# A four-layer gated graph network on one core: sums cleared on DVE, table copies reordered, separate loads, a smaller last node block

## The chip, the cores and the metric

The kernel runs on one NeuronCore of a Trainium2 chip. The metric is the device time of one execution in microseconds. Five engines work beside each other, each with its own in-order queue: PE (matrix products, into PSUM), DVE and ACT (elementwise work), POOL (here mainly the gathers by index) and SP (which only issues DMAs). They meet through semaphores.

## The reference, cut to what matters

A graph of 3125 nodes and 53125 edges (sorted by destination) passes through three dense stages and then through four gated layers, the part that the change touches. For one gated layer, with `h` per node and `e` per edge:

```python
new  = e @ C + (h @ D)[dst] + (h @ E)[src] + biases        # per edge
sig  = sigmoid(new)
num  = segment_sum(sig * (h @ B + b)[src], dst)
den  = segment_sum(sig, dst)
h    = h + relu(batch_norm(h @ A + a + num / (den + 1e-6))) # per node
e    = e + relu(batch_norm(new))                            # per edge
```

After the last layer the result is the network's input of this part plus `h` (a residual).

## The kernel before, in words

Nodes lie in columns: `k.x` and `k.h` are 128 features by 3136 node columns (3125 and padding, 49 windows of 64). Edges come in 104 groups of 512 (`G`), four groups (`U`, slots `u`) to a round, 26 rounds (`R`). `gates_with_nodes` is one gated layer.

POOL (`gather_rounds`) issues four indirect DMAs a group from the table `t256` (two values per source node). The first 16 use `k.src` directly; later ones wait for DVE's copy of the next indices (L907) and for the group four before to be gated. SP loads, per group, edges (`load_edges`: `e_in`, and one or two earlier `new`) and twice the 64 destination rows of the group's window (`load_window`, L2717), all counted on one semaphore per slot, `s_load`. DVE makes the one-hot of destinations (`scatter.hot`, L950); PE turns it (`turn`) and ACT copies it (`turned`). PE's `edge_terms` (L2850, L2853) multiplies window rows and edges into `ps_new`; DVE adds the gathered rows (`new`, L3009); ACT takes the sigmoid (L2804); DVE multiplies by the gathered second half (`gated`, L3013) and takes statistics of `new` (L2985, gathered round by round at L2988). PE's `sums` (L969) adds `gated` and `sig` by destination window into PSUM, and DVE adds them to `k.acc` (`scatter.add`, L996), two groups later.

Three rounds behind (`LAG`), `NodeTiles` finishes 128 node columns a round: `add_eps` (L2602), `invert` (L2606), `lift` (L2611), `multiply` (L2617), then `add_own` (L2623), which adds PE's own-node product (`product`, L2596) that `sums` makes in the same PSUM bank, and `count` (L2628). 23 blocks (`EARLY`) are done so; the last 192 columns (`REST`) follow the last group. Then DVE aggregates the node statistics (L3063), ACT takes the root (L2816), DVE makes scale and shift (L3065 to L3068). Eight pieces (`PIECES`) follow: ACT relu (L2819), DVE addition to `k.h` (L3076), PE products of the next layer's table (L2480), copied in turns by DVE (L2496) and ACT (L2500) and stored by SP (`NextTable`). PE runs `BUSY` fill products (L2935) before the table. POOL clears `k.acc` with one memset (L2704) once the last block is multiplied; in the last layer it adds `h` to `x` in seven chunks instead (L2701). Last, DVE aggregates the edge statistics (L3081), and a root and four small steps make the edges' scale and shift, used by the next layer's relu (`relu_of`, L2777).

A layer after the first starts with `DstTerms`: PE makes destination rows of all nodes (L2550), DVE adds the bias (L2557), SP stores them (L2566) and reads windows back once the first store has landed. PE, ACT and DVE go through the first groups in a written order: in layer 1 (`embeds`) PE's embedding product of a group's edges (`embed`, L2863) stands between destination products, and `edge_terms` of the first group stands behind the staging of all destination rows.

## Time and profile before

| | us |
|---|---|
| median of 3 runs | 3404.75 |
| lowest and highest | 3399.16, 3405.02 |
| the profiled execution | 3401.78 |
| its span | 3399.8 |

One execution was profiled. Its time lies 1.98 us over its span (first to last instruction). Busy times of engines are sums over the whole span; most of it is loops in which several engines overlap, so a busy share says little about any one stretch. Instructions are named by line, operation and tiles; tiles of the gated layers begin with `g_in`. All times in the rows are microseconds from the span's start unless said otherwise.

### The profile page before, as it was taken

What the parts mean: (1) busy time and instruction counts of PE and PEld (TensorE: products, weight loads), DVE (VectorE), ACT (ScalarE), POOL (GpSimd) and SP (SyncE); (2) the same over time, 40 slices, a digit from 0 to 9 for tenths busy, and PEclk for the clock granted to TensorE, in tenths of its full rate; (3) what the DMA queues carried; (4) which work ended last, traced back from release to release, by engine and by line L of the source; (5) the groups of instructions that cost most, each with busy time, mean ns of one, the idle gap of its engine ahead of it and who ended that gap; (6) DMA issues with size and microseconds to landing.
All of it is one profiled execution on the core that took longest, in us unless ns stands there. A gap on an engine that the chain in (4) does not pass through costs nothing. (4 is left out here: it accounts for less than half of the span.)

```text
span 3399.8 us, 76450 instructions
## 1 busy us (share of the span) xinstructions
PE 2920.9 (86%) x19355; PEld 2466.7 (73%) x19355; DVE 2273.9 (67%) x5342; ACT 1612.5 (47%) x2824; POOL 2229.4 (66%) x2176
## 2 busy tenths in 40 slices
PE   4888888699996888888799999988888887887875
PEld 3776766344455888887688888778888877887875
DVE  6999988573334566665577777657677766676766
ACT  4777777686652222232344444434343334444443
POOL 5777777233214777776577777567777756777775
PEclk9999999799997999998899999989899988889897
DMA  3444443000004767775799999688888858877874
GB/s 124 123 123 122 119 122 112 6 1 0 10 28 146 220 215 217 216 217 155 255 327 317 322 321 320 228 260 266 257 262 267 257 180 280 262 260 259 262 256 153
DMA packets 432239, 666.79 MB, mean 196 GB/s; under 512 B 70790, under 2 KB 206152, under 8 KB 431897
## 3 DMA queue, kind: packets, MB, share of 16 engines
q1 hardware_dynamic: 338970, 420.30, 36.4%
q0 software_dynamic: 93184, 245.50, 25.2%
q8 instruction: 37, 0.61, 0.1%
q14 instruction: 48, 0.39, 0.0%
HBM read 533.99 MB, written 131.53 MB: 196 GB/s over the span
## 5 line engine op out<-in xcount | busy, mean ns | idle before, releaser
L2642 POOL DMA_INDIRECT g_in_rows<-t,g_in_idx x1600 | 1593.5, 996 | 510.2 <-issue 430.1
L2804 ACT ACTIVATE g_in_sig<-g_in_new 128x512 f32<-128x512 f32 x416 | 262.5, 631 | 1184.8 <-DVE g_in_new L3009 1176.3
L2850 PE MATMUL g_in_new<-g_in_dst_rows,g_in_onehot_t 128*128 128x256 f32 x1664 | 545.7, 411 | 112.9 <-ACT g_in_onehot_t L2786 91.6
L1511 POOL DMA_INDIRECT e_in_rows<-t,all_src x416 | 420.6, 1011 | 128.0 <-issue 125.6
L3009 DVE TENSOR_TENSOR g_in_new<-g_in_new,g_in_rows 128x512 f32<-128x512 f32 x416 | 285.5, 686 | 272.0 <-DMA g_in_rows<-t,g_in_idx 248.0
L969 PE MATMUL g_in_sum<-g_in_onehot,g_in_sig 128*128 128x64 f32 x3328 | 452.3, 280 | 0.0
L2853 PEld LDWEIGHTS g_in_new<-all_mats,g_in_e 128*128 128x128 f32 x2496 | 403.8, 204 | 39.1
L969 PE MATMUL g_in_sum<-g_in_onehot,g_in_gated 128*128 128x64 f32 x3328 | 430.3, 274 | 0.0
L969 PEld LDWEIGHTS g_in_sum<-g_in_onehot,g_in_gated 128*128 128x128 f32 x3328 | 419.5, 198 | 0.0
L969 PEld LDWEIGHTS g_in_sum<-g_in_onehot,g_in_sig 128*128 128x128 f32 x3328 | 417.5, 197 | 0.0
L2853 PE MATMUL g_in_new<-all_mats,g_in_e 128*128 128x128 f32 x2496 | 403.7, 287 | 0.0
L2850 PEld LDWEIGHTS g_in_new<-g_in_dst_rows,g_in_onehot_t 128*128 128x128 f32 x1664 | 274.4, 202 | 171.6 <-issue 108.4
L3013 DVE TENSOR_TENSOR g_in_gated<-g_in_sig,g_in_rows 128x512 f32<-128x512 f32 x416 | 290.4, 698 | 97.4 <-ACT g_in_sig L2804 84.4
L2777 ACT ACTIVATE g_in_relu<-g_in_new_in,layers_in_shift_edge,layers_in_scale_edge 128x512 f32<-128x512 f32 x416 | 323.3, 801 | 56.1 <-DMA g_in_dst_rows<-t_dst 55.5
L950 DVE TENSOR_TENSOR g_in_onehot<-all_place,all_iota 128x256 f32<-128x256 f32 x416 | 176.3, 425 | 239.0 <-PE g_in_sum L969 234.2
L2883 PE MATMUL g_in_t<-all_ident,g_in_new 128*128 128x128 f32 x1248 | 197.8, 282 | 132.2 <-DVE g_in_new L3009 131.7
L2042 POOL CAST e_in_moving<-counts_in_counts 128x1024 f32<-128x1024 uint8 (+1 forms) x49 | 89.2, 1821 | 289.3 <-PE e_in_sum L2056 241.2
L2883 PEld LDWEIGHTS g_in_t<-all_ident,g_in_new 128*128 128x128 f32 x1248 | 143.3, 144 | 153.0 <-DVE g_in_new L3009 129.6
L1770 ACT ACTIVATE counts_in_counts<-e_in_count 128x350 f32 x416 | 192.9, 464 | 129.2 <-PE e_in_count L1824 124.0
L2030 ACT ACTIVATE e_in_moving<-counts_in_counts 128x1024 f32<-128x1024 uint8 (+3 forms) x119 | 203.7, 1734 | 59.8 <-PE e_in_sum L2056 58.2
L2810 ACT ACTIVATE g_in_new_t<-g_in_t 128x512 f32<-128x512 f32 x312 | 184.0, 590 | 94.5 <-PE g_in_t L2883 80.1
L2985 DVE BATCH_NORM_STATS2 g_in_stat<-g_in_new_t 128x6 f32<-128x512 f32 x312 | 213.5, 684 | 0.0
(259 smaller groups left out, 4904.4 us busy)
## 6 DMA issues: line engine op xcount, KB each, us to landing
g_in_new_in<-new SPq DMA_DIRECT2D x416, 256.0 KB
new<-g_in_new_t SPq DMA_DIRECT2D x312, 256.0 KB
g_in_e_in<-in_attr_t SPq DMA_DIRECT2D x208, 256.0 KB
g_in_e_in<-e SPq DMA_DIRECT2D x208, 256.0 KB
e_in_attr<-in_attr SPq DMA_DIRECT2D x104, 256.0 KB
g_in_dst_rows<-t_dst SPq DMA_DIRECT2D x832, 32.0 KB
e<-g_in_e SPq DMA_DIRECT2D x104, 256.0 KB
g_in_rows<-t,g_in_idx POOLq DMA_INDIRECT x1600
```

Of the source, the lines that this page charges most:

```text
L969: last = pe.matmul(ps[:, a * W:(a + 1) * W], tile, self.onehot[:, slot, q, :], start=n == 0, stop=n == len(tiles) - 1)
L1511: pool.indirect_dma_start(out=rows[:, u, q, :], out_offset=None, in_=table, in_offset=bass.IndirectOffsetOnAxis(ap=k.src[:, g * T + q:g * ...
L2030: act.activation(self.moving[:, n % self.SLOTS, 0:of, 0:size(c)], part, ACT.Copy).then_inc(self.s_by_scalar, 1)
L2642: pool.indirect_dma_start(out=rows[:, u, q, :], out_offset=None, in_=table, in_offset=bass.IndirectOffsetOnAxis(ap=source, axis=0)).then_i ...
L2777: last = act.activation(out[:, j.two, :], values[:, j.slot, :], ACT.Relu, bias=k.shift_edge[:, l:l + 1], scale=k.scale_edge[:, l:l + 1])
L2804: act.activation(sig[:, j.two], new[:, j.two], ACT.Sigmoid).then_inc(s_sig, 1)
L2850: pe.matmul(ps_new[j.two][:, 2 * n * P:2 * (n + 1) * P], onehot_t[:, j.two, n * P:(n + 1) * P], dst_rows[:, j.slot, :], start=True, stop=F ...
L2853: last = pe.matmul(ps_new[j.two][:, q * P:(q + 1) * P], e[:, j.slot, q * P:(q + 1) * P], wC, start=False, stop=q == 2 * n + 1)
L2883: last = pe.transpose(ps_t[j.two][:, q * P:(q + 1) * P], new[:, j.two, q, :], k.ident[:])
L2985: dve.bn_stats(stat4[:, j.slot, :], new_t[:, j.slot, 0:ELAST if j.last else GE]).then_inc(s_bn, 1)
L3009: dve.tensor_tensor(new[:, j.two], edge_terms, rows[:, u, :, 0:P], ALU.add).then_inc(s_new, 1)
L3013: dve.tensor_tensor(gated[:, j.two], sig[:, j.two], rows[:, u, :, P:2 * P], ALU.mult).then_inc(s_gated, 1)
```

## The change

The sums `k.acc` are no longer cleared at once by POOL: as soon as a node block is multiplied, DVE clears its columns (`clear`; in the last layer it adds `h` to `x` there, 23 blocks in the loop and two at the end). POOL does nothing but gather. The remaining columns are split: block 23 (128 columns) is finished after the sums of group 102, and only 64 columns (`REST`) wait for the last group. Their own-node product goes to `ps_new[0]` (`last_product`), ahead of the last sums; inside the loop the own-node product stands ahead of the wait for `gated`. In the last group the two outstanding additions and the own-node step stand ahead of `gated`. Window rows get their own semaphores (`s_win`), for which only `edge_terms` waits; the second group's edges are loaded behind the first group's window. `edge_terms` of the first group no longer waits for all staging. The addition to `h` runs one piece ahead of the table copies on DVE. Edge scale and shift are made at the start of the next layer. There are 4 fill products for 6. A new test sends a graph whose last group doesn't start in the last window to the general branch.

```diff
-BUSY = 6
+BUSY = 4
-REST = NP - EARLY * P
+REST = NP - (EARLY + 1) * P
@@ prepare
+            dve.tensor_scalar(early_end[:], first[:, G - 1:G], float(NP - W), None, ALU.is_lt)
+            then(dve.tensor_tensor(late_any[:], late_any[:], early_end[:], ALU.max))
@@ NodeTiles
+    def last_product(self, pe, bank):
+        pe.matmul(bank[:, 0:P + REST], mat(self.k, LAYER_MATS + 5 * self.layer + 3), self.k.h[:, EARLY * P:NP], start=True, stop=True).then_inc(self.s_own, 1)
+    def clear(self, dve, at):
+        n = at.stop - at.start if isinstance(at, slice) else P
+        dve.tensor_scalar(self.k.acc[:, :, at], self.k.ones[:, 0:n].unsqueeze(1).broadcast_to([P, 2, n]), 0.0, None, ALU.mult)
+    def add_last_own(self, dve, i, at, n, bank):
+        dve.wait_ge(self.s_own, 1)
+        self.finish(dve, i, at, n, bank[:, at.start - EARLY * P:at.stop - EARLY * P])
@@ POOL
-            if final:
-                for c in range(NCH):
-                    pool.tensor_tensor(chunk(k.x, c), chunk(k.x, c), chunk(k.h, c), ALU.add).then_inc(s_xh, 1)
-            else:
-                pool.wait_ge(nodes.s_part, EARLY + 1)
-                pool.memset(k.acc[:], 0.0)
@@ SP: load_window
-                                 k.dram["t_dst"][bass.ds(window, W), :]).then_inc(s_load[j.slot], 16)
+                                 k.dram["t_dst"][bass.ds(window, W), :]).then_inc(s_win[j.slot], 16)
...
                 dst.store(sp, 0)
-                load_edges(At(0, 1))
                 sp.wait_ge(dst.s_first, 16)
                 load_window(At(0, 0))
+                load_edges(At(0, 1))
                 load_window(At(0, 1))
@@ ACT
+            if layer:
+                act.activation(std[:, 1:2], k.edge_moments[:, 1:2], ACT.Sqrt, bias=k.ln_eps[:]).then_inc(s_edge_std, 1)
+            act.activation(loaded[:], k.ln_eps[:], ACT.Sigmoid)
+            if layer:
+                act.wait_ge(s_edge_terms, 1)
+            turned(At(0, 0))
+            relu_of(At(0, 0))
+            turned(At(0, 1))
+            relu_of(At(0, 1))
             relu_of(At(0, 2))
@@ PE: edge_terms, sums, start, end
                 pe.wait_ge(s_oht, j.g + 1)
+                pe.wait_ge(s_win[j.slot], 32 * (j.round + 1))
                 pe.wait_ge(s_load[j.slot], 16 * loads * (j.round + 1))
...
-                pe.wait_ge(s_gated, j.g + 1)
-                pe.wait_ge(scatter.s_oh, j.g + 1)
                 wait(pe, scatter.s_acc, j.g - 1)
                 if own is not None:
                     nodes.product(pe, j.two, own, n)
+                pe.wait_ge(s_gated, j.g + 1)
+                pe.wait_ge(scatter.s_oh, j.g + 1)
...
+            edge_terms(At(0, 0))
+            if dst is not None:
                 pe.wait_ge(dst.s_staged, NCH)
                 pe.wait_ge(dst.s_bias, 1)
-            edge_terms(At(0, 0))
...
-            sums(At(R - 1, U - 1), slice(EARLY * P, NP), REST)
+            pe.wait_ge(s_new, G - 1)
+            nodes.last_product(pe, ps_new[0])
+            sums(At(R - 1, U - 1))
@@ DVE: start, node_work, last group, end
+            scatter.hot(dve, At(0, 0))
+            scatter.hot(dve, At(0, 1))
+            if layer:
+                dve.wait_ge(s_edge_std, 1)
+                then(dve.reciprocal(std[:, 1:2], std[:, 1:2]))
...
             dve.memset(dst_rows[0:W, :, P:2 * P], 0.0).then_inc(s_blank, 1)
             dve.memset(dst_rows[W:P, :, 0:P], 0.0).then_inc(s_blank, 1)
...
                 if u == 3:
                     nodes.multiply(dve, i, P)
+                    cleared(nodes.columns(i))
+            def cleared(at):
+                if final:
+                    dve.tensor_tensor(k.x[:, at], k.x[:, at], k.h[:, at], ALU.add).then_inc(s_xh, 1)
+                else:
+                    nodes.clear(dve, at)
...
+                if j.last:
+                    scatter.add(dve, At(r, u, -2))
+                    nodes.add_own(dve, EARLY - 1, nodes.columns(EARLY - 1), P, At(r, u, -1))
+                    scatter.add(dve, At(r, u, -1))
                 dve.wait_ge(s_sig, j.g + 1)
...
+            full = slice(EARLY * P, (EARLY + 1) * P)
+            nodes.add_eps(dve, EARLY, full, P, G - 1)
...
+            nodes.add_last_own(dve, EARLY, full, P, ps_new[0])
+            nodes.count(dve, EARLY, full)
             scatter.add(dve, At(R - 1, U - 1))
...
+            dve.bn_aggr(moments[:], nodes.stats[:]).then_inc(s_mom, 1)
+            cleared(full)
+            cleared(rest)
...
+            counted(At(R - 1, U - 2))
             counted(At(R - 1, U - 1))
...
-                    if i >= 1:
-                        table.vector(dve, 2 * (i - 1))
+                    if i >= 2:
+                        table.vector(dve, 2 * (i - 2))
             if not final:
+                table.vector(dve, TILE_PAIRS - 1)
                 dve.wait_ge(s_stat, R)
-                dve.bn_aggr(moments[:, 1, :], k.stats[:]).then_inc(s_mom, 1)
...
+                dve.bn_aggr(k.edge_moments[:], k.stats[:])
```

## Rows read from the trace of the kernel before

**Rows 1.** The page's costliest groups: count, busy us, mean ns, idle before and releaser.

```profile
L2642 POOL DMA_INDIRECT g_in_rows<-t,g_in_idx x1600 | 1593.5, 996 | 510.2 <-issue 430.1
```

**Rows 2.** Busy time by stretch, inside layer 1: PE, PEld, DVE, ACT, POOL, PEclk, DMA, GB/s.

```profile
1760.00:1860.00 100.00, 100.00 (x717) 88.83 (x716) 75.13 (x174) 44.22 (x80) 75.05 (x78) 1.00 0.96 319
```

**Rows 3.** Order of time, end of layer 2: start, us, engine, line, operation, [idle before].

```profile
2774.06 0.69 DVE L3009 TENSOR_TENSOR g_in_new<-g_in_new,g_in_rows 128x512 f32<-128x512 f32 x1 [3.20 <-DMA g_in_rows<-t,g_in_idx]
...
2775.45 0.69 DVE L3013 TENSOR_TENSOR g_in_gated<-g_in_sig,g_in_rows 128x512 f32<-128x512 f32 x1 [0.70 <-ACT g_in_sig L2804]
...
2776.69 0.98 PE L2596 MATMUL g_in_sum<-all_x_and_h,all_mats 128*128 128x192 f32 x2 [1.23 <-DVE gated_in_acc L996]
...
2781.11 0.29 DVE L996 TENSOR_TENSOR gated_in_acc<-gated_in_acc,g_in_sum 128x128 f32 x1 [3.32 <-PE g_in_sum L969]
...
2783.84 5.32 POOL L2704 MEMSET gated_in_acc<- 128x6272 f32 x1 [13.15 <-DVE g_in_node_part L2617]
...
2784.72 0.80 DVE L3063 BATCH_NORM_AGGREGATE g_in_moments<-g_in_node_stats 128x2 f32<-128x144 f32 x1
...
2787.15 2.05 DVE L2988 TENSOR_SCALAR layers_in_stats<-g_in_stat 128x24 f32<-128x24 f32 x1
...
2789.37 1.97 PE L2480 MATMUL g_in_new<-all_mats,all_x_and_h 128*128 128x256 f32 x8 [0.77 <-DVE all_x_and_h L3076]
...
2791.85 1.99 PE L2480 MATMUL g_in_t<-all_mats,all_x_and_h 128*128 128x256 f32 x8 [0.52 <-DVE all_x_and_h L3076]
...
2804.97 2.95 DVE L3081 BATCH_NORM_AGGREGATE g_in_moments<-layers_in_stats 128x2 f32<-128x624 f32 x1
...
2808.87 0.16 DVE L3087 TENSOR_TENSOR layers_in_shift_edge<-all_cols,layers_in_shift_edge 128x1 f32<-128x1 f32 x1
...
2810.08 1.61 PE L2538 MATMUL g_in_new<-layers_in_layer_rows,all_ones 1*128 1x128 f32 x6 [5.49 <-PEq L139]
```

**Rows 4.** Groups by line and shape, the four layers: count, busy us, mean ns, idle.

```profile
L2606 DVE RECIPROCAL g_in_node_near<-g_in_node_near 128x128 f32<-128x128 f32 x83 | 78.4, 945 | 0.0
...
L2602 DVE TENSOR_SCALAR g_in_node_near<-gated_in_acc 128x128 f32 x76 | 17.4, 228 | 0.0
...
L2606 DVE RECIPROCAL g_in_node_near<-g_in_node_near 128x192 f32<-128x192 f32 x4 | 5.4, 1352 | 0.1
```

**Rows 5.** Order of time, end of layer 1, DVE.

```profile
2184.77 0.33 DVE L2623 SCALAR_TENSOR_TENSOR all_x_rows<-g_in_sum,all_cols,g_in_node_part 128x128 f32<-128x128 f32 x1
...
2187.02 0.29 DVE L996 TENSOR_TENSOR gated_in_acc<-gated_in_acc,g_in_sum 128x128 f32 x1 [1.30 <-PE g_in_sum L969]
```

**Rows 6.** Order of time, end of layer 3.

```profile
3367.22 8.10 POOL L2701 TENSOR_TENSOR all_x_and_h<-all_x_and_h 128x512 f32<-128x512 f32 x7
...
3371.29 3.85 DVE L3013 TENSOR_TENSOR g_in_gated<-g_in_sig,g_in_rows 128x512 f32<-128x512 f32 x1 [0.69 <-ACT g_in_sig L2804]
...
3379.91 0.29 DVE L996 TENSOR_TENSOR gated_in_acc<-gated_in_acc,g_in_sum 128x128 f32 x1 [3.87 <-PE g_in_sum L969]
```

**Rows 7.** POOL's waits in layers 1, 2, 3: us in total, times, longest.

```profile
POOL g_in_rows L2642 <- DVE g_in_idx L907: 20.7, 42, 8.2
...
POOL g_in_rows L2642 <- DVE g_in_idx L907: 26.5, 68, 3.8
...
POOL g_in_rows L2642 <- DVE g_in_idx L907: 19.2, 39, 3.9
```

**Rows 8.** Order of time, starts of layers 1 and 2.

```profile
1644.72 2.08 PE L2863 MATMUL g_in_emb<-g_in_e_in,all_mats 128*128 128x512 f32 x2 [7.82 <-DMA g_in_dst_rows<-t_dst]
...
2242.41 0.81 ACT L2777 ACTIVATE g_in_relu<-g_in_new_in,layers_in_shift_edge,layers_in_scale_edge 128x512 f32<-128x512 f32 x1 [5.95 <-DMA g_in_dst_rows<-t_dst]
```

**Rows 9.** The chain that ended last, start of layer 3: start, us, what.

```profile
2832.29 4.61 DMA g_in_dst_rows<-t_dst
```

**Rows 10.** Order of time inside layer 0: one gather and DVE beside it.

```profile
1240.04 0.69 DVE L3013 TENSOR_TENSOR g_in_gated<-g_in_sig,g_in_rows 128x512 f32<-128x512 f32 x1 [0.70 <-ACT g_in_sig L2804]
...
1240.14 1.41 POOL L2642 DMA_INDIRECT g_in_rows<-t,g_in_idx  x1 [0.30 <-issue]
```

More of the change, by code:

```diff
@@ L3014, in step @@
                 next_idx(dve, k, idx, s_idx, At(r, u, U))
+                if j.last:
+                    return
                 done = At(r, u, -scatter.behind)
[L3016 to L3019 removed]
                 counted(At(r, u, -1))
```

89 lines of the change are left out of this document (37 added, 52 removed).

## The prediction, made before the change was run

> **What bounds the kernel now.** The page's slices and the busy time by stage come first. They show four gated layers in the last two thirds of the span (the last from 2810.08 [rows 3] to 3399.8), each a long loop of 104 groups between a short start and a short end. The page's list of costliest groups names the loop's bound. 1600 recorded gathers keep POOL busy 996 ns each, with 430.1 us of issue time between them [rows 1]. That is (1593.5 + 430.1) / 1600 = 1.27 us a gather, and 416 gathers make 526 us of each layer. Nothing in the change shortens a gather. Layer 1 has a second bound: PE is busy 100.00 of 100 us there, and the DMA engines 0.96 [rows 2]. So the change can win only where POOL stands still: at a layer's end, where every engine works through a chain on DVE, PE and ACT [rows 3 to 6], and at a layer's start, where POOL has issued its 16 early gathers and waits for the first groups [rows 7 to 9]. For these I read the order of time of both stretches, instruction by instruction, and then POOL's waits.
>
> **1. End of layers 0 and 2, down to the first table product [rows 3, 4].** Layer 2 stands for both.
> *Own product ahead.* The last gated product ends at 2775.45 + 0.69 = 2776.14. The own-node product starts only at 2776.69, after an addition of sums, and ends at 2777.67; the 16 sum products follow. After the change it runs while the sigmoid does. Of these 1.53 us I keep 0.1 for the hand-over and 0.2 because the product's modelled end overlaps the first sum. The two additions and the own-node step that now stand ahead of the gated product fit mostly into its 0.70 us wait; I take an overshoot of 0.25. Gain 0.95, between 0.4 and 1.4.
> *64 nodes left.* From the last addition (2781.11) to the aggregate (2784.72) six DVE steps on 192 columns take 3.61. The reciprocal takes 1.352 for 192 columns and 0.945 for 128, so 0.54 for 64: 0.81 less. The other five lose 128 columns at about 1 ns each: 0.64 less. Gain 1.45. The same six steps for the other 128 columns, about 3.61 - 0.41 - 0.3 = 2.9, now lie beside the sum products (2777.67 to 2781.0, 3.4), so they cost nothing while PE takes that long.
> *Clears behind the aggregate.* Two clears (0.3 and 0.2) run while ACT takes a square root; they end about 0.15 after it. Loss 0.15.
> *No memset on POOL.* POOL's memset runs from 2783.84 to 2789.16. DVE's 24-column scale, issued at 2787.15, takes 2.05 and ends with it; the first table products start at 2789.37. Without it the scale takes about 0.2: 1.85 less. The statistics of one more group (0.69) move in front of it, and the addition to h, so far hidden behind the stall, shows its 0.42. Gain 0.75, between 0.3 and 1.2.
> Sum 0.95 + 1.45 - 0.15 + 0.75 = 3.0.
>
> **2. Table and edge statistics, layers 0 to 2 [rows 3].** Chunks of table products start 2.48 apart (2789.37, 2791.85) for 1.99 of products, because each addition to h waits behind the copy before it. With the addition one piece ahead, what is late next is ACT: copy, then relu, then the addition, beside two chunks of products. I take 2.1 a chunk, six intervals: 2.4 gained (2.0, PE's own pace, would give 3.0). The aggregate over the edge statistics starts at 2804.97 and takes 2.95; the root and four small steps behind it end at 2809.03, and the next layer starts at 2810.08. Root and steps move to the next layer's start, where ACT and DVE wait for loads anyway: 1.1 gained. The last store must then land within those 2.95 us; if not, up to 0.7 of this is lost. Fewer fill products (4 for 6): if PE's clock then falls to its lower level, the first chunk takes up to 1.97 longer, in two layers.
> Layers 0 and 2: 3.0 + 2.4 + 1.1 = 6.5 each.
>
> **3. End of layer 1 [rows 5].** PE lags there. The own-node step of group 102 is at 2184.77, because its sums have just ended. It now stands ahead of the last gated product, which so starts near 2185.5 and ends near 2186.2. The 2.9 us of the 128-column steps follow: the last addition comes near 2189.1 instead of 2187.02. These 2.1 lost eat the 1.45 + 0.75 - 0.15 gained. I take 0 here and 3.5 for the table. Layers 0 to 2 together 16.5.
>
> **4. End of layer 3 [rows 6].** POOL's seven additions of x and h (8.10) stop a gated product for 3.85 instead of 0.69: 3.16 come back. Own product and overshoot: 0.8. Fewer columns 1.45, less 0.1 for two small additions: 5.3 us. POOL's queue holds nothing behind its additions or memset.
>
> **5. Starts of layers 1 to 3 [rows 7 to 9].** POOL waited for DVE's indices 20.7 us in 42 waits, 26.5 in 68, 19.2 in 39. At 0.30 each as the usual hand-over, 8.1, 6.1 and 7.5 us are real waits, all at the starts. They can be won at most, 21.7 together; at least nothing. In layer 1 PE stood 7.82 us because its embedding product waited for destination rows, and the other destination products were queued behind it [rows 8]. With its own semaphore it waits only for edges loaded at the layer's begin. But SP now loads the second group's edges behind the first window's, so the second embedding product waits instead, with destination products, and the relu on ACT, queued behind: an estimated 1.6. Gain 6.2. In layers 2 and 3 the relu of the fourth group waits (5.95 in layer 2) for a load whose last part, the window, is issued behind the edges and lands 4.61 later [rows 8, 9]. The edges alone land earlier, but SP still issues six stores ahead of them. I take a little over half of each wait: 3.3 and 2.5. Sum 12.0. The edge scale and shift are now made first (about 0.8 on DVE, a root on ACT); the relu, and PE behind it, wait for them, but the edges land later than that.
>
> **6. What is added.** Per layer 23 rounds get one DVE step: a clear of 256 columns (layers 0 to 2) or an addition of 128. The nearest row is a 128-column step of 228 ns [rows 4]; a clear should take between that and twice that, 0.3. DVE waits for gathers or sums at this place, so its own time is hidden; if the cover goes, 92 x 0.3 = 28 us are on the path. What is not hidden is POOL: a gather that starts while DVE multiplies two tensors in SBUF took 1.41 instead of 0.95, and ended after DVE's 1240.73 [rows 10]. A 0.3 us step meets the start of a gather in one case of four (0.3 of 1.27) and holds it 0.15: 0.04 each, 92 x 0.04 = 3.5 us. Below: nothing. Above: 14, if they meet it at every other round. The test of the last window in the preparation costs two tiny steps, 0.2.
> The Trainium skill, page "SBUF — State Buffer", section "Who interferes with whom", speaks against this step: a DVE `tensor_scalar` can take both shared ports, and then GpSimd cannot write descriptors until it ends, while `tensor_tensor` is said not to stop them. The trace agrees that scale and memset exclude each other [rows 3], and differs on the two-tensor product, which did hold a gather [rows 10].
>
> **Sum.** 16.5 + 5.3 + 12.0 - 3.7 = 30.1 us. The profiled execution took 3401.78 us (span 3399.8), which leaves 3371.7. It lies 3.0 under the median of the runs, 3404.75, which leaves 3374.7. Forecast 3374.
>
> **Rivals.**
> *The starts don't move* (0.18). SP's queue decides, since the second group's edges and the stores are as late as before; then 12.0 is missing: 3386. For it: six stores and a DVE chain stand ahead of the fourth group's load. Against: PE's 7.82 is put down to destination rows alone.
> *POOL never waits at the starts* (0.08): 21.7 for 12.0, and 3.5 not paid: 3361.
> *Each clear holds a gather for its full length* (0.07): 92 x 0.3 = 28 for 3.5: 3398, no change. This is what the skill's rule would make of it, if every clear met a gather. For it: POOL is never idle in the loop. Against: 83 reciprocals and 76 scales sit in the same places, and the loop's gathers still average 996 ns.
> *Slower: the steps hold POOL and wait for it as well* (0.04). The stalled scale shows DVE waiting for POOL [rows 3]. The place is the fourth group of each of 92 rounds; the price must be over (30.1 + 3.5) / 92 = 0.37 us a round before the kernel is slower. At 0.46, the most that the held gather lost, it is 42 us: 3413.
> *It doesn't do what it says* (0.01): the new test sends the program to its general branch, far slower.
>
> **How the numbers follow.** The forecast with all parts has 0.62, around 3374. Without the starts 3386, with holds of 14 us 3385, with both 3396; the other way 3361. I leave a little outside and take 3358 to 3394. A change of 0.2% (6.8 us) is about what a measurement of this kernel can tell. Faster: 0.62 + 0.18 + 0.08 = 0.88. Same 0.07. Slower 0.05.
>
> **What would show it.** Gathers should still average about 1.0 us. The scale should take 0.2, the last gated product of layer 3 0.69, table chunks should start 2.1 apart, the next layer about 4.0 after the last copy. POOL's waits for indices should fall to about 10 us in all beyond their hand-overs. The forecast is wrong if gathers grow longer in the loop, if POOL waits as long at the starts, or if the last addition of layers 0 and 2 isn't 1 us nearer to the last gated product.

## The result, and the profile after

The changed kernel takes 3386.89 us (median of 7 executions, 3380.28 to 3388.67), the kernel before 3404.75 beside it. The ratio is 0.9944, with a 95% interval of 0.9926 to 0.9962: 13 to 25 us faster, about 19. The profiled execution took 3380.82 us, its span 3377.2, which is 22.6 less than the span before.

The forecast was 3374 (3358 to 3394, faster with 0.88). The direction and the range hold, but the middle of the range is 13 us away. Of the 30.1 us of its sum the two profiled executions show 21.0 (3401.78 to 3380.82), and they lie at the layers' ends. The 12.0 us that were to come from the starts did not come; the rival "the starts don't move", with a chance of 0.18, had given 3386.

Where the 22.6 us lie, from POOL's first and last gather of each layer in the two traces ("loop" is first gather to the end of the last one, "gap" from there to the next layer's first gather):

| stretch | before | after | difference | forecast |
|---|---|---|---|---|
| span's start to the first gather of layer 0 | 1056.75 | 1059.63 | +2.9 | +0.2 |
| layer 0: loop, gap | 535.37, 41.33 | 535.92, 33.44 | +0.6, -7.9 | 0, -6.5 |
| layer 1: loop, gap | 539.86, 44.23 | 537.57, 41.44 | -2.3, -2.8 | -6.2, -3.5 |
| layer 2: loop, gap | 553.15, 39.99 | 557.27, 35.01 | +4.1, -5.0 | -3.3, -6.5 |
| layer 3: loop, rest of the span | 556.52, 32.6 | 551.12, 25.8 | -5.4, -6.8 | -2.5, -5.3 |

The four ends (gaps and rest) gave 22.5 us where the forecast had 21.8, and 20.2 to 25.0 in the eight later profiles that have the same ends (the changed kernel once more and the runs on starts below). The agreement of the sums is better than that of their parts: by layer the four miss the forecast by +1.4, -0.7, -1.5 and +1.5. (The forecast's 3.5 us for held gathers would lie in the loops and isn't in the column.) The loops differ by several us from one execution of the same kernel to the next: the changed kernel run once more had 557.19 in layer 3 where this trace has 551.12, and the first gather of layer 0 came between 1057.24 and 1064.85 in the 13 profiled executions with the changed code. So the +2.9 of the first row, the +4.1 and the -5.4 are not read as effects. (All 13 lie behind the 1056.75 of the one profile before; whether something in front of the layers did become longer stays open.)

The gathers, from the page's costliest groups of the changed kernel (count, busy us, mean ns, idle before), answer to [rows 1]: the same 996 ns.

```profile
L2661 POOL DMA_INDIRECT g_in_rows<-t,g_in_idx x1600 | 1592.9, 996 | 508.7 <-issue 439.8
```

The end of layer 2 in order of time, changed kernel, answers to [rows 3]:

```profile
2770.26 0.49 PE L2625 MATMUL g_in_new<-all_x_and_h,all_mats 128*128 128x192 f32 x2
...
2771.03 0.68 DVE L3053 TENSOR_TENSOR g_in_gated<-g_in_sig,g_in_rows 128x512 f32<-128x512 f32 x1
...
2774.90 0.29 DVE L999 TENSOR_TENSOR gated_in_acc<-gated_in_acc,g_in_sum 128x128 f32 x1 [0.52 <-issue]
...
2775.45 0.55 DVE L2610 RECIPROCAL g_in_node_near<-g_in_node_near 128x64 f32<-128x64 f32 x1
...
2777.11 0.83 DVE L3098 BATCH_NORM_AGGREGATE g_in_moments<-g_in_node_stats 128x2 f32<-128x150 f32 x1
...
2780.16 0.18 DVE L3016 TENSOR_SCALAR layers_in_stats<-g_in_stat 128x24 f32<-128x24 f32 x1
...
2780.81 2.82 PE L2483 MATMUL g_in_new<-all_mats,all_x_and_h 128*128 128x256 f32 x8 [3.54 <-DVE all_x_and_h L3114]
...
2783.43 2.76 PE L2483 MATMUL g_in_t<-all_mats,all_x_and_h 128*128 128x256 f32 x8
...
2795.36 2.95 DVE L3120 BATCH_NORM_AGGREGATE layers_in_edge_moments<-layers_in_stats 128x2 f32<-128x624 f32 x1
```

The own product stands ahead of the gated product. From the gated product to the last addition it is 3.87 us (5.66 before), from there to the aggregate 2.21 (3.61), the 24-column scale takes 0.18 (2.05). The first two chunks of the table took 2.82 and 2.76 here, partly at PE's lower clock (last section), unlike in layer 0, whose first chunks show the pace that the new order allows:

```profile
1611.22 1.97 PE L2483 MATMUL g_in_new<-all_mats,all_x_and_h 128*128 128x256 f32 x8 [1.29 <-DVE all_x_and_h L3114]
1613.02 1.89 PE L2483 MATMUL g_in_t<-all_mats,all_x_and_h 128*128 128x256 f32 x8
1615.30 1.99 PE L2483 MATMUL g_in_new<-all_mats,all_x_and_h 128*128 128x256 f32 x8 [0.39 <-DVE all_x_and_h L3114]
```

They start 1.80 and 2.28 apart, and the seven chunks 1.97 apart on average; before, it was 2.48 at first [rows 3] and 2.43 on average.

Ends of layers 1 and 3, answering to [rows 5] and [rows 6]: own-node step, gated product and last addition of layer 1, then gated product and last addition of layer 3.

```profile
2177.66 0.35 DVE L2642 SCALAR_TENSOR_TENSOR all_x_rows<-g_in_sum,all_cols,g_in_node_part 128x128 f32<-128x128 f32 x1 [1.63 <-PE g_in_sum L972]
...
2178.67 0.69 DVE L3053 TENSOR_TENSOR g_in_gated<-g_in_sig,g_in_rows 128x512 f32<-128x512 f32 x1
...
2182.54 0.29 DVE L999 TENSOR_TENSOR gated_in_acc<-gated_in_acc,g_in_sum 128x128 f32 x1 [0.52 <-issue]
...
3356.04 0.69 DVE L3053 TENSOR_TENSOR g_in_gated<-g_in_sig,g_in_rows 128x512 f32<-128x512 f32 x1
...
3360.61 0.29 DVE L999 TENSOR_TENSOR gated_in_acc<-gated_in_acc,g_in_sum 128x128 f32 x1 [1.21 <-PE g_in_sum L972]
```

In layer 1 DVE's own-node step waits 1.63 us for PE's sums, and the gated product is queued behind it. In layer 3 the gated product takes 0.69 instead of 3.85.

POOL's waits in layers 1, 2 and 3 of the changed kernel (us in total, times, longest), answering to [rows 7]:

```profile
POOL g_in_rows L2661 <- DVE g_in_idx L910: 12.4, 23, 5.2
...
POOL g_in_rows L2661 <- DVE g_in_idx L910: 21.1, 49, 3.8
...
POOL g_in_rows L2661 <- DVE g_in_idx L910: 21.4, 44, 3.6
```

Less 0.30 a wait, as the forecast counted, these are 5.5, 6.4 and 8.2 us, 20.1 in all; it was 21.7. The starts of layers 1 and 2 say why (order of time, answering to [rows 8]; SPq rows are issues of SP):

```profile
1642.35 2.08 PE L2874 MATMUL g_in_emb<-g_in_e_in,all_mats 128*128 128x512 f32 x2 [5.11 <-DMA g_in_new_in<-new]
...
2222.78 4.04 SPq L2569 DMA_DIRECT2D t_dst<-g_in_dst_stage  x5
2226.86 1.19 SPq L2572 DMA_DIRECT2D t_dst<-g_in_dst_stage  x1
2228.09 0.91 SPq L2724 DMA_DIRECT2D g_in_e_in<-e  x1
...
2233.25 0.81 ACT L2791 ACTIVATE g_in_relu<-g_in_new_in,layers_in_shift_edge,layers_in_scale_edge 128x512 f32<-128x512 f32 x1 [7.40 <-DMA g_in_new_in<-new]
...
2236.92 0.94 POOL L2661 DMA_INDIRECT g_in_rows<-t,g_in_idx  x1 [3.79 <-DVE g_in_idx L910]
```

The 7.82 us of PE's first embedding product are gone, and the second one now waits 5.11, for the edges that the change put behind the first window. In layer 2 the relu of the fourth group no longer waits for a window, but 7.40 us for its edges: SP issues six stores for 5.2 us ahead of them. The wait has changed its name and did not get shorter (5.95 before).

### The profile page after: what moved, and what is told of

The parts are those of the page before. It is cut to its first block and busy times, and to the rows that moved or that the text cites. A ratio compares the mean times of both kernels' runs of the same rounds, so it can differ in the third digit from the quotient of the medians.

```text
span 3377.2 us, 76786 instructions
## 1 busy us (share of the span) xinstructions
PE 2929.9 (87%) x19343; PEld 2477.9 (73%) x19343; DVE 2291.5 (68%) x5468; ACT 1611.6 (48%) x2828; POOL 2206.0 (65%) x2166
```

## The experiments

Theory: all of the gain is at the ends, and the starts are set by SP's in-order queue, where each load that stands behind a wait becomes the next late one. Rivals: the starts did bring their 12 us and the clears in the loop took them back; or the first groups' own pace on PE, DVE and ACT sets the starts. Times, ratios with their 95% intervals, and POOL's waits in layers 1, 2, 3, less the usual 0.30 us each. Each ratio is to the kernel before measured beside it (3402.44 to 3405.45), so kernels are better compared by ratio than by time:

| kernel | us | ratio (interval) | waits |
|---|---|---|---|
| kernel before | 3404.75 | | 8.1, 6.1, 7.5 |
| changed | 3386.89 | 0.9944 (0.9926 to 0.9962) | 5.5, 6.4, 8.2 |
| changed, once more | 3382.37 | 0.9937 (0.9917 to 0.9957) | 7.2, 7.1, 7.7 |
| starts as before | 3383.26 | 0.9926 (0.9909 to 0.9942) | 8.1, 6.0, 8.4 |
| second group's edges first | 3381.58 | 0.9929 (0.9913 to 0.9946) | 5.8, 5.3, 7.5 |
| fourth group's edges first | 3387.08 | 0.9946 (0.9929 to 0.9963) | 5.1, 5.9, 7.9 |
| both | 3380.90 | 0.9924 (0.9907 to 0.9941) | 5.5, 5.0, 7.3 |
| fifth and sixth too | 3372.99 | 0.9905 (0.9881 to 0.9928) | 5.2, 2.2, 2.7 |
| ACT's order too | 3374.36 | 0.9911 (0.9888 to 0.9935) | 5.1, 0.8, 4.9 |
| kept edges too | 3373.15 | 0.9912 (0.9892 to 0.9931) | 2.9, 3.1, 7.3 |
| kept edges, gated ahead | 3369.48 | 0.9903 (0.9884 to 0.9923) | 2.9, 4.9, 6.1 |
| gated ahead alone | 3381.58 | 0.9934 (0.9911 to 0.9958) | 4.4, 6.9, 8.1 |
| clears back on POOL | 3392.24 | 0.9967 (0.9952 to 0.9982) | 4.8, 7.2, 11.1 |
| six fill products | 3380.32 | 0.9935 (0.9915 to 0.9954) | 6.1, 7.0, 10.9 |

**The starts as before, all else as changed.**

```diff
-    k.dram["t_dst"][bass.ds(window, W), :]).then_inc(s_win[j.slot], 16)
+    k.dram["t_dst"][bass.ds(window, W), :]).then_inc(s_load[j.slot], 16)
-loads = 1 + len(since)
+loads = 3 + len(since)
-pe.wait_ge(s_win[j.slot], 32 * (j.round + 1))
 ... (in words)
 SP:  load_edges(At(0, 0)); dst.store(sp, 0)
+     load_edges(At(0, 1))
      sp.wait_ge(dst.s_first, 16); load_window(At(0, 0))
-     load_edges(At(0, 1))
 PE:  edge_terms(At(0, 0)) behind the wait for staging; ACT's first copies and relus in their old order
```

> The changed kernel with the layers' starts alone put back as they were before: windows on the same semaphores as the edges, edges of the second group ahead of the wait for the first store, first edge terms behind the staging, ACT's old order. Theory (SP's order decides when the edges land, so separate semaphores only moved the wait from windows to edges): POOL's real waits in layers 1 to 3 stay near 20 us (19.7 in the changed kernel, 21.2 before), and the time is that of the changed kernel within 4 us, 3387 to 3391. Rival (the starts did bring the 12 us of the forecast and something else ate a gain of the same size in the loop): real waits as now or up to 8 longer, and a time near 3399.

DVE's order at the start, with the edge scale and shift made there, stays as changed. Measured 3383.26, ratio 0.9926: below the 3387 to 3391 expected, not slower than the changed kernel, with waits of 22.5 us. So the part of the change that deals with the starts is worth nothing that shows in the time; no 12 us had been won and lost again.

**One move at a time in SP's order.** The second group's edges ahead of the wait for the first store:

```diff
 dst.store(sp, 0)
+load_edges(At(0, 1))
 sp.wait_ge(dst.s_first, 16)
 load_window(At(0, 0))
-load_edges(At(0, 1))
```

> The changed kernel with one move undone: the second group's edges are loaded ahead of the wait for the first store of destination rows, as before the change, and no longer behind the first window. Theory (the edges' place in SP's queue is what the start of layer 1 now waits for): PE's wait ahead of the second embedding product falls from 5.11 us to under 1, POOL's wait in layer 1 from 5.21 to 0.3 to 2; layers 2 and 3 keep waits of about 6 and 8 us in all because the fourth group's edges are no earlier; the time falls by 3 to 5 us to about 3383. Rival (the eight destination products at PE's lower clock, or DVE's staging, set the start): PE's wait is replaced by one for products, POOL's wait stays over 4, time 3387.

PE's wait ahead of the second embedding product in layer 1 fell from 5.11 to 1.53 us, and those 1.53 are for a step of DVE. But the product of the fourth group then waited 6.94 for edges, and POOL's waits in layer 1 stayed: 4.80 and 1.54 us, the longer one 4.9 us later in the layer than in the changed kernel. The load does set PE's wait, and moving it pays nothing that shows by itself. The expected 3383 for the time agrees with the 3381.58, but layer 1 isn't where it is from.

The fourth group's edges and window ahead of the six stores:

```diff
+load_edges(At(0, 3))
+load_window(At(0, 3))
 for c in range(1, NCH):
     dst.store(sp, c)
-load_edges(At(0, 3))
-load_window(At(0, 3))
```

> The changed kernel with the edges and the window of the fourth group issued ahead of the six stores of destination rows, which come last now; the second group's edges stay where the change put them. Theory: in layer 2 the relu of the fourth group no longer waits 7.40 us (5 us of issue lie ahead of its load no more), POOL's real waits in layers 2 and 3 fall from 14.3 to 5 or less, layer 1 keeps its 5.2; time 8 to 10 us below the changed kernel, near 3378. Rival (DMA transfers share the engines with the 16 early gathers and can't land earlier, or DVE's and PE's chain through the first groups is the bound): the relu waits as long or the next wait takes its place, real waits in layers 2 and 3 over 11, time 3385 or more.

The relu of the fourth group in layer 2 waited 1.22 instead of 7.40 us, as expected; the next relu, the fifth group's, waited 8.78:

```profile
2230.21 0.81 ACT L2791 ACTIVATE g_in_relu<-g_in_new_in,layers_in_shift_edge,layers_in_scale_edge 128x512 f32<-128x512 f32 x1 [1.22 <-DMA g_in_new_in<-new]
...
2241.08 0.81 ACT L2791 ACTIVATE g_in_relu<-g_in_new_in,layers_in_shift_edge,layers_in_scale_edge 128x512 f32<-128x512 f32 x1 [8.78 <-DMA g_in_new_in<-new]
```

POOL's waits stayed at 5.9 and 7.9, the time at 3387.08 (3378 was expected). The theory's figure was missed by its own logic: further down SP's queue another load of edges was as late.

Both moves:

> Both moves of SP's order at once: second group's edges ahead of the wait for the first store, fourth group's edges and window ahead of the other six stores. Theory: the two gains add, real waits of POOL in layers 1 to 3 fall from 19.7 to 7 or less, time 12 to 14 us below the changed kernel, 3373 to 3375, which is what the forecast had wanted of the starts. Rival (loads compete with each other and with the early gathers): what one start wins another loses, waits over 14, time over 3381.

17.8 us of waits (7 or less were expected) and 3380.90 (3373 to 3375): missed as well. Layer 2 of this kernel, SP's issues and ACT:

```profile
2228.27 0.95 SPq L2572 DMA_DIRECT2D t_dst<-g_in_dst_stage  x1
2232.46 0.36 SPq L2724 DMA_DIRECT2D g_in_e_in<-e  x1
...
2236.70 0.81 ACT L2791 ACTIVATE g_in_relu<-g_in_new_in,layers_in_shift_edge,layers_in_scale_edge 128x512 f32<-128x512 f32 x1 [8.96 <-DMA g_in_new_in<-new]
```

The last store is issued by 2229.22, and SP issues nothing until 2232.46: it stands at its wait for all six stores, and the fifth group's edges, which have nothing to do with them, are queued behind it.

**The third station.** Edges of the fifth group ahead of the stores, of the sixth ahead of the wait for them:

```diff
 (both moves, and)
+load_edges(At(1, 0))
 for c in range(1, NCH):
     dst.store(sp, c)
+load_edges(At(1, 1))
 sp.wait_ge(dst.s_rest, 16 * (NCH - 1))
 ...
-load_edges(ahead)
+if dst is None or not isinstance(r, int) or r or u >= 2:
+    load_edges(ahead)
 load_window(ahead)
```

> The SP order of the run with both moves, and two more loads moved: the edges of the fifth and sixth group (round 1, slots 0 and 1) no longer stand behind the wait for all stores of destination rows; the fifth's go ahead of the six stores, the sixth's right behind them, and only the windows of these groups wait. Theory (each load in SP's queue that stands behind a wait becomes the next late one; with both earlier moves it was the fifth group's, whose relu waited 8.96 us in layer 2 and 9.02 in layer 1): that wait falls under 3 us, POOL's real waits in layers 2 and 3 fall from 11.9 in that run to 5 or less, time 6 to 10 us below it, 3371 to 3375. Rival (the sum of waits is set by the pace of the first groups on PE, DVE and ACT, which is why four orders all gave 17 to 20 us): the sum stays at 15 or more and the time at 3379 to 3383.

The relu of the fifth group in layer 2 waits 2.26 us (8.96), POOL's waits in layers 2 and 3 are 2.2 and 2.7, and the time is 3372.99, ratio 0.9905: 7.9 us below the run with both moves, where 6 to 10 were expected. The interval of this one ratio still touches those of the kernels above. What makes the gain sure is that three more kernels below keep this order. In each of the two comparisons that also hold the start of the changed kernel, the mean with this order is lower: 3373.6 (this and the next kernel) for 3381.6 (gated ahead alone), and 3372.7 (both kernels with kept edges) for 3382.0 (changed once more, six fills), 8 and 9 us with an uncertainty of 4 to 5. The waits agree: 10.1 to 13.9 us in all four, 17.8 or more in every other kernel. The third move without the first two was not run; the fourth group's relu, which ACT makes ahead of the fifth's, would still stand at its 7.40 us there.

The fifth group's relu in layer 2, and POOL's waits in layers 1 to 3 of this kernel:

```profile
2232.81 0.81 ACT L2794 ACTIVATE g_in_relu<-g_in_new_in,layers_in_shift_edge,layers_in_scale_edge 128x512 f32<-128x512 f32 x1 [2.26 <-DMA g_in_new_in<-new]
```

```profile
POOL g_in_rows L2661 <- DVE g_in_idx L910: 12.4, 24, 5.4
...
POOL g_in_rows L2661 <- DVE g_in_idx L910: 21.4, 64, 1.7
...
POOL g_in_rows L2661 <- DVE g_in_idx L910: 16.2, 45, 2.3
```

**ACT's order in the first round**, on top of that:

```diff
-relu_of(At(r, u, 3))
+first = isinstance(r, int) and r == 0
+if not first:
+    relu_of(At(r, u, 3))
 (copies of the step)
+if first:
+    relu_of(At(r, u, 3))
```

> The run before this one, and in the first round of each layer ACT makes a group's relu (three groups ahead) behind the copies of its step and not ahead of them, so that a late load of edges holds only the relu. Theory (SP's order decides): 0 to 3 us below the run before, POOL's real waits in layers 1 to 3 at most 6 in all. Rival (ACT's in-order queue is what turns one late load into a late group): a step of over 5 us below the run before.

3374.36 and 10.8 us of waits, where at most 6 were expected: no difference that can be told from none. The step of over 5 us that the rival wanted did not come, so ACT's queue was not the cause.

**The station left in layer 1.** There the waits had stayed at 5.2. SP and DVE of the run with the fifth and sixth group's edges:

```profile
1660.41 1.15 SPq L2731 DMA_DIRECT2D g_in_dst_rows<-t_dst  x2
1661.61 0.58 SPq L2765 DMA_DIRECT2D e<-g_in_e  x1
...
1664.00 0.75 DVE L2970 SCALAR_TENSOR_TENSOR g_in_e<-g_in_emb,all_cols,g_in_relu 128x512 f32<-128x512 f32 x1 [7.26 <-DMA e<-g_in_e]
```

DVE may write the fifth group's edges only when the first group's, in the same slot, are stored, and that store stands behind a window, which stands behind the wait for all stores. So two stores were moved ahead of it:

```diff
 load_edges(At(1, 1))
+for u in range(2 if keeps else 0):
+    keep(At(0, u))
 sp.wait_ge(dst.s_rest, 16 * (NCH - 1))
```

> The run with the edges of the fifth and sixth group moved, and in layer 1 two stores more: the kept edge values of the first two groups go out ahead of the wait for all stores of destination rows. In that run DVE's edge step of the fifth group in layer 1 waited 7.26 us for the first of these stores, which stood behind the fifth group's window. Theory (whatever stands behind a wait in SP's queue becomes the next late one, and layer 1 is bound by PE afterwards, so that a start won there is kept): this wait goes, POOL's real waits in layer 1 fall from 5.2 to 2 or less, the tenth gated product of layer 1 moves from 74.4 us behind the first gather to 70 to 72, and its last addition from 553.6 to 549 to 551; time 2 to 4 us below that run, 3368 to 3371. Rival (layer 1 has a pace that no start can change): the wait goes but the tenth gated product stays at 74, time as there.

The wait fell from 7.26 to 5.37 us only, POOL's in layer 1 from 5.2 to 2.9 (2 or less expected). The tenth group after the first is gated 72.0 us behind the first gather (74.5), the last addition comes 552.0 behind it (553.6), and 72.5 and 551.1 in the next kernel with the same start: in part as expected. The time, 3373.15 where 3368 to 3371 were expected, shows nothing of it; layer 3 had 7.3 us of waits in this profile, with the same code that had 2.7 in the run with the fifth and sixth edges. The trace shows what still holds the store: SP issues it at 1653.84, with no idle time ahead of it, but behind the six stores of destination rows and the sixth group's edges, which it issues from 1645.95 on; DVE's step follows at 1659.01.

**The last group's order.** The gated product ahead of the own-node step, alone and with the last kernel:

```diff
 if j.last:
     scatter.add(dve, At(r, u, -2))
-    nodes.add_own(dve, EARLY - 1, nodes.columns(EARLY - 1), P, At(r, u, -1))
-    scatter.add(dve, At(r, u, -1))
 (gated product, next indices)
 if j.last:
+    nodes.add_own(dve, EARLY - 1, nodes.columns(EARLY - 1), P, At(r, u, -1))
+    scatter.add(dve, At(r, u, -1))
     return
```

> The changed kernel, with the last group's gated product put back ahead of the own-node step of group 102 and the addition of its sums; only the earlier addition stays ahead of it. Theory (the last gated product of layer 1 stands 12.1 us behind the last gather instead of 9.8 because that own-node step waits for sums on PE): 12.1 falls to 9.6 to 10.5 in layer 1 and 5.8 to about 4.8 in layer 2; a part of it is given back before the last addition, since DVE makes the two steps later; 0.3 to 1.2 us a layer, time 1 to 4 us below the changed kernel. Rival (PE is simply later in layer 1, whatever DVE's order): 12.1 stays within 0.5.

> The run before this one together with the last group's gated product ahead of the own-node step. Theory: the two gains add, another 1 to 3 us less, 3366 to 3369. Rival: what the gated product wins DVE's 128-column steps give back behind it; no difference.

Alone, the end of layer 1 shows the step behind the gated product:

```profile
2174.88 0.69 DVE L3051 TENSOR_TENSOR g_in_gated<-g_in_sig,g_in_rows 128x512 f32<-128x512 f32 x1 [0.34 <-ACT g_in_sig L2817]
2176.17 0.35 DVE L2642 SCALAR_TENSOR_TENSOR all_x_rows<-g_in_sum,all_cols,g_in_node_part 128x128 f32<-128x128 f32 x1 [0.60 <-PE g_in_sum L972]
...
2180.44 0.29 DVE L999 TENSOR_TENSOR gated_in_acc<-gated_in_acc,g_in_sum 128x128 f32 x1 [0.52 <-issue]
```

The gated product stands 10.3 us behind the last gather instead of 12.1, as the theory had it, but the last addition comes 5.56 behind the gated product instead of 3.87. PE bounds layer 1, so its end is better measured from a gated product well before it: from the 101st to the last addition it is 18.66 us here (18.65 with kept edges), 19.25 to 19.27 in all eleven other profiles of changed code, and 16.98 before the change. So 0.6 of the 2.3 us lost come back. From the own-node step on, DVE's 128-column steps run to that addition with no wait for another engine; they, more than the gated product, set this end. In layers 0 and 2 the last addition comes 8.9 and 8.5 us behind the last gather, but 10.5 and 9.3 with kept edges, and 9.3 to 11.4 and 8.9 to 10.3 in the profiles with the other order, so no gain can be read there. With 3381.58 and 3369.48 both runs lie near where 1 to 4 us less were expected, inside what a comparison can't separate. The last one, 0.9903 (0.9884 to 0.9923), has the lowest median of all, about 13 us below the changed kernel beside it (3382.37).

The changed kernel in that same comparison:

> The changed kernel itself once more, beside the others of this comparison and on the same chip. Both theories: 3380 to 3390 us, POOL's real waits in layers 1 to 3 at 18 to 21 us, first gather of layer 0 at 1058 to 1065, as in the runs before.

As expected, but for waits of 22.0 us, 1 above the range given. Its profiled span is 11.2 us longer than that of the first profile, with the same code; a single loop of a single profile therefore shows no effect of a few us.

**Clears and additions back on POOL**, all else as changed:

```diff
 gather_rounds(pool, ...)
+if final:
+    for c in range(NCH):
+        pool.tensor_tensor(chunk(k.x, c), chunk(k.x, c), chunk(k.h, c), ALU.add).then_inc(s_xh, 1)
+else:
+    pool.wait_ge(nodes.s_part, EARLY + 2)
+    pool.memset(k.acc[:], 0.0)
 ... (DVE, the first in each round)
-cleared(nodes.columns(i))
-cleared(full)
-cleared(rest)
```

> The changed kernel without the clears and the additions of x and h in DVE's rounds: POOL's memset (layers 0 to 2) and POOL's seven additions (layer 3) at the layers' ends are back. Theory (the DVE steps in the loop are free, and the ends pay for POOL): the loops keep their lengths within 3 us and gathers their mean of 996 ns; layers 0 to 2 pay 1 to 2 us each for a 24-column scale or an addition to h that waits for the memset, layer 3 pays 2 to 4 for a stopped gated product; time 5 to 10 us above the changed kernel, 3392 to 3397. Rival (clears in the loop hold gathers, 3.5 us by the forecast, up to 28): the loops get 3.5 us shorter or more, and the time is that of the changed kernel or less, at most 3388.

3392.24, ratio 0.9967 (0.9952 to 0.9982). The gathers of this kernel (costliest groups), and the last gated product of its layer 3 (order of time):

```profile
L2661 POOL DMA_INDIRECT g_in_rows<-t,g_in_idx x1600 | 1592.1, 995 | 511.6 <-issue 434.3
```

```profile
3362.26 3.28 DVE L3058 TENSOR_TENSOR g_in_gated<-g_in_sig,g_in_rows 128x512 f32<-128x512 f32 x1
```

Without the 92 DVE steps the gathers are as long (995 ns), and the loops are 535.18, 537.21, 552.52 and 558.65 us: none is shorter by more than the executions differ. The tables of layers 0 to 2 start 1.2 us later behind the first relu (2.94 for 1.73), and layer 3's last addition comes 2.6 later. That is 6.2 us at the ends for POOL's work there, against nothing that shows for the same work on DVE in the loop.

**Six fill products instead of four:**

```diff
-BUSY = 4
+BUSY = 6
```

> The changed kernel with six fill products instead of four ahead of the first table products, as before the change. Theory (with four PE's clock is lower at times when the table starts: its first chunk took 1.97 us in layer 0 but 2.8 to 3.8 in layer 1 and up to 3.1 in layer 2): the first chunk of layers 1 and 2 takes 1.97 to 2.5, 0 to 3 us less in all. Rival (the clock there depends on what PE did before the fill products; before the change, with six, layer 1's first chunk took 3.61 as well): layer 1 stays over 2.8, time as the changed kernel within 3 us.

Layer 1's first table chunk took 1.97 us, and layer 2's too:

```profile
2187.36 1.97 PE L2483 MATMUL g_in_new<-all_mats,all_x_and_h 128*128 128x256 f32 x8 [1.82 <-DVE all_x_and_h L3114]
```

With four it took 3.35 in the changed kernel's layer 1, after PE had stood idle for 3.54 us since the last fill product; with six it stood idle for 1.82. Layer 2 proves less, since its first chunk took 1.97 in ten of the twelve profiles with four as well. What differs between those twelve profiles is how long the fill products themselves took. The fill products of layers 0 and 1, changed kernel, then of layers 1 and 2 before:

```profile
1604.97 4.96 PE L2949 MATMUL g_in_oh<-all_mats 128*128 128x512 f32 x8
...
2181.26 3.65 PE L2949 MATMUL g_in_oh<-all_mats 128*128 128x512 f32 x8
...
2186.72 5.37 PE L2935 MATMUL g_in_oh<-all_mats 128*128 128x512 f32 x12
...
2780.77 7.83 PE L2935 MATMUL g_in_oh<-all_mats 128*128 128x512 f32 x12
```

Layer 1 keeps PE busy almost to its end. There the granted clock over the fill products was 1.00, the four (eight matmuls) were done in 3.65 us, and PE stood idle until the table. In layer 0 it was 0.74, they took 4.96 us and reached nearer to the table. In all thirteen cases of 3.65 us the table's first chunk was slow, in all 23 cases of 4.70 to 6.23 us it took 1.97, layer 1 of the run with ACT's order (5.35 us) among them. Before the change, also with six, layer 1's took 5.37 us at a clock of 1.00, PE was idle for 3.18 and the chunk took 3.61; the memset held the table up in every layer there, and in layers 0 and 2 the fill products took 7.64 and 7.83 us at 0.70 and 0.68 and nearly reached it. So the rival has its part: what PE did before decides how much time a given number of fill products covers. The theory holds so far as the fill products must reach near the table's start. The price is on the other side, since in layer 0 PE was still at its fill products and the table started 0.6 later. The time, 3380.32, can't be told from that of the changed kernel beside it.

## Why the prediction was right, and where it was not

*1. Ends of layers 0 and 2, 3.0 each: 4.4 and 3.1.* In layer 2 the gated product came 1.0 us later behind the last gather (an overshoot of 0.25 was taken) and the last addition 1.8 nearer to it: 0.8 for 0.95. The 64 nodes gave 1.40 for 1.45, the clears behind the aggregate cost 0.03 for 0.15, the memset's absence gave 1.0 for 0.75. What the prediction named as a sign against it, a last addition less than 1 us nearer to the gated product, did not come (1.1 and 1.8 nearer). But the way from the last gather to the last addition, 11.8 and 10.4 us before, is 9.3 to 11.4 in layer 0 and 8.9 to 10.3 in layer 2 over the eleven profiles that keep this order of steps, so of the 4.4 and 3.1 only the 2.3 behind the last addition are steady.

*2. Table and edge statistics, 3.5 a layer: 3.5, 2.7 and 1.8.* Chunks start 1.97 apart on average in layer 0, not 2.1: 2.7 for 2.4 (six intervals of 0.38 make 2.3 of it). The next layer's first gather comes 4.9 us behind the aggregate over the edges (5.7): 0.8 for 1.1. In layer 2 the lower clock of the first chunks took 1.7 of it back, which is the risk that the prediction had named and not counted; the run with six fill products tells when it comes. In layer 1 the first chunk was slow before the change too (3.61); there the table gave 2.3 and the stretch behind the aggregate 0.4.

*3. End of layer 1, 0 down to the table: 0.1.* From the last gather to the last addition 13.71 us became 15.99. These 2.3 us, the same from the 101st gated product on in every profile of the changed order, are the 2.1 of the prediction, by the path it gave: own-node step behind PE's sums, then the 128-column steps. In the run with the gated product ahead 1.7 of them stay, so the steps carry the larger part.

*4. End of layer 3, 5.3: 4.9* from the last gather to the first relu, with 3.16 of it the gated product. The other 1.9 us of that stretch lie behind the last addition to `x`, which follows the first relu by 5.48 us in both; from that relu to the end it was between 12.3 and 14.1 us in the profiles of the changed code (14.3 before), so they are not counted as the change's.

*5. Starts, 12.0: 1.6 by POOL's waits in this trace, and nothing on average.* This is the step that failed. The five kernels with the changed start and the ends near the change (changed, once more, gated ahead, POOL's clears, six fills) have 19.4 to 24.0 us of waits, mean 21.7; the two with the old start 21.7 and 22.5. The mistake is in the sentence that PE's wait in layer 1 was "put down to destination rows alone". The releaser in [rows 8] named what was late last; it did not say how soon the next thing in SP's queue would be late. The prediction saw that the second group's edges move behind the window and estimated 1.6 for it; it was 5.11. In layers 2 and 3 it took "a little over half" of a wait whose other part, the edges, was as late. What held the starts were three waits of SP one behind the other: for the first store, for the issue of the other six, for their landing. Loads that needed none of them stood behind each. Removing the first two, one by one or together, gave nothing that shows; removing all three brought 8 to 12 us of POOL's waits and about that in time. Layer 1 is a case apart: the 100th gated product after the first (the 101st) came 2.3 us sooner behind the first gather than before (534.3 for 536.6), and exactly this was lost at its end by point 3.

*6. What is added, -3.7: nothing that shows.* A clear takes 0.286 us, as estimated. But it holds a gather by far less than the 0.15 that the term took: in the changed kernel's layers 0 to 2, 65 gathers overlap a clear and take 0.952 us on average, none over 1.0, and the 32 of them that start beside one take 0.959. One of them:

```profile
1141.68 0.28 DVE L2629 TENSOR_SCALAR gated_in_acc<-all_ones 128x256 f32<-128x256 f32 x1
1141.83 0.96 POOL L2661 DMA_INDIRECT g_in_rows<-t,g_in_idx  x1 [0.30 <-issue]
```

The row [rows 10] was a bad neighbour for two reasons. It is a product of two SBUF tensors, and a clear reads one. And it is long: of the gathers that started beside a gated product with under 0.2 us of it left, 39 in layers 0, 2 and 3, the mean is 0.969, and a step of 0.29 us leaves little more to any gather. Layer 3 tells the two apart, since its step adds two SBUF tensors: the 14 gathers that started beside it took 0.970, none over 1.0. So the shortness alone is enough, and the whole term is under 1 us. What the prediction read as a difference between [rows 10] and the Trainium skill fits that page's rule on two SBUF inputs (last section). (The 83 reciprocals and 76 scales that the prediction counts in [rows 4] are those from 1300 us on; the four layers have 92 of each.)

So the range held for the reason of points 1 to 4, and because it was wide enough for the rival "the starts don't move", whose 3386 is what was measured. The main case, with 0.62 and 3374, failed. Without step 5 and without the 3.5 for holds the sum is 30.1 - 12.0 + 3.5 = 21.6, and 3401.78 - 21.6 = 3380.2, beside 3380.82 measured; the missing 12.0 and the unpaid 3.5 offset each other in part, which is luck. Of the rivals, "the starts don't move" was right in its mechanism, that SP's queue decides. "Each clear holds a gather its full length" and "slower" fall with the run that put the clears back on POOL: the loops don't get shorter. "POOL never waits at the starts" would have needed what the run with the fifth and sixth group's edges did, and even that left 10 us.

## What to carry to other kernels

A wait in a trace names what came last, not what would come next. Where loads are issued from one in-order queue, write down for each load which waits stand ahead of it in that queue, and move everything that doesn't need a wait ahead of it, all at once: moving one or two of three measured as nothing here and looked like proof that the place doesn't matter. At a layer's end it was worth taking the memset and the additions off POOL, which DVE's steps on the path had waited out (2.05 us for a scale of 0.18, 3.85 for a product of 0.69), even though a step per round was added to DVE where it waits anyway. And a step that is put ahead of another in an in-order engine must be costed by what it waits for in each layer: the same order lost 2.3 us in layer 1, where PE is late, and nothing in layers 0 and 2.

## What the runs showed of the hardware

Which DVE step holds a gather depends on where its inputs lie, and on how much of the step is left. In the changed kernel's layers 0, 2 and 3, 136 gathers started beside a gated product (two inputs in SBUF) with at least 0.2 us of it to run: 135 of them took over 1.0 us, 1.19 on average and 1.46 at most. 119 that started so beside the addition of new terms of the same 128x512 shape, with one input in PSUM, took 0.945, and 35 beside a reciprocal, which has one input, 0.946. With no DVE step beside them at their start, 411 took 0.945. All 329 gathers over 1.0 us in the four layers started beside a DVE step with two SBUF inputs or within 0.02 us ahead of one: a gated product, an addition to the edges, a one-hot or, in six cases, the 128-column `lift`. Together the 1664 gathers take 82 us longer than at 0.945 each, so it is worth a look which inputs DVE's long steps take from SBUF in the layers that POOL bounds. The Trainium skill, page "SBUF — State Buffer", section "Who interferes with whom", says that a DVE step with two SBUF inputs contends with a GpSimd one that reads SBUF, and that one with at most one such input doesn't outside the two-port modes. These numbers agree with both. The same section infers that a two-input tensor step leaves descriptor writing alone; here the gather as a whole is held, and no run shows whether at its reading of indices or at its writing of descriptors.

PE's clock at a table's start. Busy time by stretch in the changed kernel (columns as in [rows 2]): the start of the table in layers 0, 1 and 2, and ahead of layer 1's the stretch with the fill products.

```profile
1611.20:1617.00 5.80, 5.39 (x24) 4.38 (x24) 3.52 (x7) 2.68 (x5) 0.00 (x0) 1.00 0.30 102
2178.00:2188.40 10.40, 5.85 (x27) 3.32 (x25) 8.58 (x29) 4.05 (x7) 0.00 (x0) 0.97 0.07 25
2188.40:2193.50 5.10, 5.04 (x16) 3.94 (x16) 1.87 (x4) 1.42 (x3) 0.00 (x0) 0.72 0.01 3
2780.80:2786.00 5.20, 5.19 (x16) 4.30 (x17) 2.50 (x5) 1.38 (x3) 0.00 (x0) 0.67 0.14 47
```

In layer 0 PE had been idle for 1.29 us and the granted clock was 1.00, the upper level (2.4 GHz), throughout. In layers 1 and 2 it had been idle for 3.54 us behind the fill products, and the granted clock over the first chunks was 0.72 and 0.67, so a good part of them ran at the lower level (1.2 GHz). In the 14 profiles of this case the 14 tables with a slow first chunk (2.78 to 3.75 us) had 3.18 to 4.75 us of idle time ahead, the 28 with one of 1.89 to 1.97 at most 2.31.
